# First attention of a graph stack: leaky ReLU split over ScalarE and TensorE, mask added in PSUM

### Which function is being tuned?

```python
h = jnp.maximum(_layernorm(x, axis=-1), 0.0)
# L0: for each node the elementwise maximum over its first 25 neighbours, then a linear layer
x = x + L0(adj, h)
# L1: first attention; the softmax runs over axis 1, the rows i
h1 = h @ W;  s1 = h1 @ a1;  s2 = h1 @ a2
e = leaky_relu(s1[:, :, None] + s2[:, None, :], 0.2)
att = softmax(where(adj > 0, e, -9e15), axis=1)
x = x + elu(att @ h1)
# L2: second attention, softmax over axis -1; L3: two graph convolutions
```

### What does the change do?

The leaky ReLU is written as 0.2 s + relu(0.8 s); of 0.2 s only the part that varies along the softmax is kept. ScalarE computes relu(0.8 (row + column)) from PSUM (`bend`). TensorE adds 0.2 times the rows and the mask (its stored blocks times the identity, which transposes them) in PSUM (`straight`), into psA and psD in turn, two tiles ahead of the values' product. VectorE adds the two, negates and takes the row minimum in one pass. The sum of tile t is inverted behind tile t's own passes, and ScalarE scales tile t's rows in step t. The transposed mask and its copies are gone. VectorE now selects tiles 5 and 6 of graph g+2 inside the first attention, where it had tile 5 there and tile 6 behind the following norm.

```diff
+            def bend(g, t):
+                if t >= 2:
+                    act.wait_ge(score_ready, 16 * g + t - 1)
+                nc.scalar.activation((tmp, hcT)[t % 2][:, :], psC[:, :], ACT.Relu, bias=colneg[:, t:t + 1]).then_inc(bend_sb, 1)
...
-                if left >= 1:
-                    move_maskT(g)
...
+                act.wait_ge(scores_sb, 2 * g + 1)
+                act.sem_inc(act_turn, 1)
+                bend(g, 0)
+                bend(g, 1)
                 for t in range(T):
                     softmax(g, 0, t)
-                    if t >= 1:
-                        scale_rows(g, t - 1)
-                scale_rows(g, T - 1)
+                    if t + 2 < T:
+                        bend(g, t + 2)
+                    scale_rows(g, t)
...
+                if layer == 0:
+                    dve.wait_ge(bend_sb, 8 * g + t + 1)
+                    dve.sem_inc(dve_turn, 1)
+                    dve.wait_ge(line_ps, 8 * g + t + 1)
+                    dve.sem_inc(dve_turn, 1)
+                    V.tensor_tensor_reduce(out=score[:, t % 2, :], in0=(tmp, hcT)[t % 2][:, :], in1=(psA, psD)[t % 2][:, :],
+                                           scale=-1.0, scalar=3e38, op0=ALU.add, op1=ALU.min,
+                                           accum_out=negmax[:, t:t + 1]).then_inc(score_ready, 1)
...
+            def attention1(g, q, ahead):
+                if ahead:
+                    select_pass(g + 2, q, 5, 0)
+                    select_pass(g + 2, q, 6, 0)
+                for t in range(T):
+                    masked(g, 0, t)
+                    if ahead:
+                        select_pass(g + 2, q, 5, t + 1)
+                        select_pass(g + 2, q, 6, t + 1)
+                    if t + 1 < T:
+                        invert_sum(g, t)
...
                 norm(q, left)
-                if left >= 2:
-                    select(g + 2, q, (6,))
                 if left >= 1:
                     reduce(g + 1, 3)
...
+            def straight(g, t):
+                line = (psA, psD)[t % 2]
+                if t == 0:
+                    pe.wait_ge(mask_ready, 3 * g + 1)
+                    pe.sem_inc(pe_turn, 1)
+                    pe.wait_ge(proj_sb, 2 * g + 1)
+                elif t == 1:
+                    pe.wait_ge(scores_sb, 2 * g + 1)
+                else:
+                    pe.wait_ge(score_ready, 16 * g + t - 1)
+                for h in range(2):
+                    nc.tensor.matmul(line[:, COLS[h]], score_w[:, 4, :], hT[:, COLS[h]], start=True, stop=False, skip_group_check=True)
+                for i in range(T):
+                    last = nc.tensor.matmul(line[:, i * P:(i + 1) * P], mask[:, i, t * P:(t + 1) * P], ident_bf[:, :],
+                                            start=False, stop=True, skip_group_check=True)
+                last.then_inc(line_ps, 1)
...
-                pe.wait_ge(maskT_sb, 8 * g + T)
                 project(g, 0)
-                for t in range(T):
+                straight(g, 0)
+                straight(g, 1)
+                for t in range(T):
+                    if t + 2 < T:
+                        straight(g, t + 2)
                     pe.wait_ge(prob_sb, 16 * g + t + 1)
                     pe.wait_ge(gz_ready, 8 * g + t + 1)
```

More of the change, by code:

```diff
@@ L74, in gnn_stack @@
         att_cols = sb("att_cols", [P, 4], F32)
-        score_w = sb("score_w", [P, 4, P], F32)
+        score_w = sb("score_w", [P, 5, P], F32)
         conv_w = sb("conv_w", [P, 4, C], F32)
@@ L102, in gnn_stack @@
         mask = sb("mask", [P, T, N], BF16)
-        maskT = sb("maskT", [P, T, N], BF16)
-        onehot = maskT[:, :, :].bitcast(F16)
+        onehot = sb("onehot", [P, T, N], F16)
         hn = sb("hn", [P, T, C], F32)
@@ L141, in gnn_stack @@
         counts = psC[:, 0:T * KINDS].rearrange("p (t c) -> p t c", t=T)
-        psDb = psD[:, :].bitcast(BF16).rearrange("p (h t i) -> p h t i", h=2, t=T)
         consts_ready = sem("consts_ready")
@@ L154, in gnn_stack @@
         dve_turn = sem("dve_turn")
+        act_turn = sem("act_turn")
         pe_turn = sem("pe_turn")
@@ L184, in gnn_stack @@
         mask_ready = sem("mask_ready")
-        maskT_ps = sem("maskT_ps")
-        maskT_sb = sem("maskT_sb")
+        bend_sb = sem("bend_sb")
+        line_ps = sem("line_ps")
         hn_ready = sem("hn_ready")
@@ L460, in projections @@
                 act.wait_ge(rows_ps, 2 * g + 1 + layer)
-                nc.scalar.mul(rowneg02[:, :], psC[:, :], SLOPE)
+                if layer == 1:
+                    nc.scalar.mul(rowneg02[:, :], psC[:, :], SLOPE)
                 act.wait_ge(columns_ps, 2 * g + 1 + layer)
-                nc.scalar.mul(colneg[:, :], psD[:, 0:T], SLOPE - 1.0).then_inc(scores_sb, 1)
+                nc.scalar.mul(colneg[:, :], psD[:, 0:T], (1.0 - SLOPE, SLOPE - 1.0)[layer]).then_inc(scores_sb, 1)
                 act.wait_ge(proj_ps, 2 * g + 1 + layer)
@@ L486, in scale_rows @@
                 nc.scalar.activation(gz[:, t % 2, :], gn[:, t, :], ACT.Copy, scale=rtotal[:, t:t + 1]).then_inc(gz_ready, 1)
-            def move_maskT(g):
-                for t in range(T):
-                    act.wait_ge(maskT_ps, 8 * g + t + 1)
-                    nc.scalar.copy(maskT[:, :, t * P:(t + 1) * P], psDb[:, t % 2]).then_inc(maskT_sb, 1)
+            def bend(g, t):
+                if t >= 2:
+                    act.wait_ge(score_ready, 16 * g + t - 1)
+                nc.scalar.activation((tmp, hcT)[t % 2][:, :], psC[:, :], ACT.Relu, bias=colneg[:, t:t + 1]).then_inc(bend_sb, 1)
             def move_probT(g, t):
@@ L556, in iteration @@
                     nc.scalar.copy(aggT[:, COLS[h]], psC[:, COLS[h]]).then_inc(aggT_sb, 1)
-                if left == 0:
-                    move_maskT(g)
                 if left >= 1:
@@ L609, in _ @@
             turned = psB[:, 0:HALF].rearrange("p (l a c) -> p l a c", l=2, a=2)
-            score_w_v = score_w[:, :, :].rearrange("p (l a) c -> p l a c", l=2)
-            nc.scalar.mul(score_w_v[:, :, 0, :], turned[:, :, 0, :], -1.0)
+            score_w_v = score_w[:, 0:4, :].rearrange("p (l a) c -> p l a c", l=2)
+            nc.scalar.mul(score_w[:, 0, :], turned[:, 0, 0, :], 1.0 - SLOPE)
+            nc.scalar.mul(score_w[:, 2, :], turned[:, 1, 0, :], -1.0)
+            nc.scalar.mul(score_w[:, 4, :], turned[:, 0, 0, :], SLOPE)
             nc.scalar.copy(score_w_v[:, :, 1, :], turned[:, :, 1, :]).then_inc(score_w_sb, 1)
@@ L747, in head, with leaky, masked @@
                 moments((1, h0[q])).then_inc(norm0_ready, 1)
[L749 to L758, removed]
+            def leaky(g, t):
                 if t >= 2:
-                    dve.wait_ge(score_ready, 16 * g + 8 * layer + t - 1)
+                    dve.wait_ge(score_ready, 16 * g + 8 + t - 1)
                 return step(V.scalar_tensor_tensor(out=(tmp, hcT)[t % 2][:, :], in0=psC[:, :], scalar=colneg[:, t:t + 1],
                                                    in1=rowneg02[:, :], op0=ALU.add, op1=ALU.min))
-            def masked(g, layer, t, made):
+            def masked(g, layer, t, made=None):
                 n = 8 * layer + t
@@ L769, in masked @@
                     dve.sem_inc(dve_turn, 1)
[L770 to L775, removed]
+                if layer == 0:
[7 more added lines that the diff above has]
+                else:
+                    dve.wait_ge(dve_step, made)
+                    V.tensor_tensor_reduce(out=score[:, t % 2, :], in0=(tmp, hcT)[t % 2][:, :], in1=mask[:, t, :],
+                                           scale=1.0, scalar=3e38, op0=ALU.add, op1=ALU.min,
+                                           accum_out=negmax[:, t:t + 1]).then_inc(score_ready, 1)
@@ L777, in attention @@
+            def attention1(g, q, ahead):
                 if ahead:
-                    select_pass(g + 2, q, t_ahead, 0)
-                made = leaky(g, layer, 0)
+                    select_pass(g + 2, q, 5, 0)
+                    select_pass(g + 2, q, 6, 0)
                 for t in range(T):
[L781 to L793, removed]
+                    masked(g, 0, t)
[4 more added lines that the diff above has]
+                        invert_sum(g, t)
@@ L795, in invert_sum, with attention2 @@
+            def attention2(g, q, ahead):
+                if ahead:
+                    select_pass(g + 2, q, 7, 0)
+                made = leaky(g, 0)
+                for t in range(T):
+                    after = leaky(g, t + 1) if t + 1 < T else None
+                    masked(g, 1, t, made)
+                    made = after
+                    if ahead:
+                        select_pass(g + 2, q, 7, t + 1)
             def invert_sum(g, t):
@@ L846, in iteration @@
                 dve.wait_ge(kinds_sb, 8 * g + 8)
-                V.tensor_scalar(flat(mask[:, :, :]), flat(kinds[:, :, :]), 0.0, BIG, ALU.is_le, ALU.mult).then_inc(mask_ready, 1)
```

(17 more changed lines are left out.)

### What does the profiler show before the change?

The page is one execution under the profiler, slowest core; times in us unless marked ns, Lnnn a source line. Parts: engine busy times, 40 slices in busy tenths (PEclk is TensorE's granted clock), DMA queues, the critical chain, the costliest instruction groups (busy, mean ns, idle before and its releaser), DMA issues.

```text
span 1855.0 us, 18800 instructions
## 1 busy us (share of the span) xinstructions
PE 974.2 (53%) x5846; PEld 645.6 (35%) x5862; DVE 1526.6 (82%) x2542; ACT 677.0 (36%) x1118; POOL 1106.0 (60%) x1055
## 2 busy tenths in 40 slices
PE   0000103356744775377644765467645775578477
PEld 0000002144422634164422633254414542545163
DVE  8989956898899988999799989999799736743563
ACT  2000002344433543354433533335433543444343
POOL 0057777776577837783777747784777577750000
PEclk9999857778877786778776887878686888788889
DMA  5223224223522144223522144214421242121000
GB/s 177 83 83 96 85 72 134 60 68 95 168 78 72 44 140 149 55 65 106 169 63 69 43 150 142 62 54 127 155 62 45 80 136 50 49 77 46 0 1 12
DMA packets 95521, 158.73 MB, mean 86 GB/s; under 512 B 20326, under 2 KB 62316, under 8 KB 95340
## 3 DMA queue, kind: packets, MB, share of 16 engines
q1 hardware_dynamic: 62060, 88.62, 14.5%
q0 software_dynamic: 33280, 68.22, 14.2%
HBM read 144.18 MB, written 12.58 MB: 85 GB/s over the span
## 4 chain that ended last, share of the span: by engine, by line
DVE 31%; POOL 23%; issue 20%; PE 17%; ACT 7%; DMA 1%; POOLq 0%; DVEq 0%; ACTq 0%
POOL gath L382 23%; DVE top L699 6%; DVE key L703 5%; PE psB L1127 4%; DVE best L742 4%; DVE score L771 3%; PE psA L1034 2%; DVE stats L660 2%; DVE key L690 2%; PE psA L1093 2%; ACT hn L515 1%; ACT maskT L492 1%; PE psB L1003 1%; DMA gath<-h_rows,order 1%; PE psC L1014 1%
## 5 line engine op out<-in xcount | busy, mean ns | idle before, releaser
L382 POOL DMA_INDIRECT gath<-h_rows,order x976 | 1025.1, 1050 | 514.8 <-issue 295.0
L699 DVE MAX8 top<-key 128x8 f16<-128x1024 f16 x256 | 309.0, 1221 | 8.3 <-DVE key L690 2.4
L742 DVE TENSOR_REDUCE best<-gath 128x128 f32<-128x3200 f32 (+3 forms) x64 | 221.7, 3476 | 60.5 <-DMA gath<-h_rows,order 60.0
L476 ACT ACTIVATE prob<-score,negmax 128x1024 f32<-128x1024 f32 x128 | 147.0, 1148 | 286.4 <-DVE negmax L771 163.9
L703 DVE MATCH_REPLACE8 key<-top,key 128x1024 f16<-128x1024 f16 x204 | 246.1, 1208 | 0.0
L1127 PE MATMUL psB<-prob,gz 128*128 128x512 f32 x256 | 139.0, 675 | 184.2 <-ACT gz L486 184.2
L1003 PE MATMUL psB<-ident,hn 128*128 128x128 f32 x192 | 52.1, 427 | 237.9 <-ACT hn L515 220.7
L1034 PE MATMUL psA<-mask,score 128*128 128x512 bf16 x752 | 165.8, 379 | 4.6 <-ACT score L547 3.7
L515 ACT ACTIVATE hn<-xs,shift,root 128x128 f32<-128x128 f32 x168 | 66.9, 481 | 206.6 <-DVE shift L673 206.6
L1127 PEld LDWEIGHTS psB<-prob,gz 128*128 128x128 f32 x256 | 48.5, 208 | 269.6 <-ACT prob L476 219.5
L1093 PE MATMUL psA<-gn,probT 128*128 128x128 f32 x1024 | 134.4, 289 | 0.0
(11 more groups left out here) (138 smaller groups left out, 1858.4 us busy)
## 6 DMA issues: line engine op xcount, KB each, us to landing
raw<-in_adj_dram SPq DMA_DIRECT2D x64, 512.0 KB, 3.4
kraw<-in_adj_dram SPq DMA_DIRECT2D x64, 512.0 KB, 5.8
gath<-h_rows,order POOLq DMA_INDIRECT x976, 2.5
h<-in_x_dram SPq DMA_DIRECT2D x8, 512.0 KB, 11.3
h_rows<-h SPq DMA_DIRECT2D x8, 512.0 KB, 7.8
xs<-in_x_dram SPq DMA_DIRECT2D x8, 512.0 KB, 4.2
hn<-agg_rows SPq DMA_DIRECT2D x8, 512.0 KB
out_dram<-xs SPq DMA_DIRECT2D x8, 512.0 KB
```

What stands on the lines that cost most here:

```text
L382: return nc.gpsimd.indirect_dma_start(out=dst, out_offset=None, in_=h0_rows[q][:, :], in_offset=bass.IndirectOffsetOnAxis(ap=order[q][:, t ...
L476: nc.scalar.activation(prob[:, t % 2, :], score[:, t % 2, :], ACT.Exp, bias=negmax[:, t:t + 1], scale=-1.0, accum_out=total[:, t:t + 1]).t ...
L699: last_pass[t] = step(V.max(top[q][:, t, eight], keys))
L742: V.tensor_reduce(out=best[:, t, :], in_=rows.rearrange("p (s c) -> p c s", c=C), axis=AX_X, op=ALU.max).then_inc(reduced, 1)
```

### How long did it take before?

| what | value |
|---|---|
| time, median of 3 runs | 1856.12 us (1855.49 to 1856.32) |
| profiled execution: its time, its span | 1857.02 us, 1855.0 us |
| busy: VectorE, GpSimd, TensorE, ScalarE | 82%, 60%, 53%, 36% of the span |
| chain that ended last, by engine | VectorE 31%, GpSimd 23%, issue 20%, TensorE 17%, ScalarE 7% |
| granted TensorE clock, mean; 1150 to 1182 us; 1724 to 1756 us | 0.81; 0.87; 0.83 |
| VectorE busy, 1150 to 1182 us (first attention of graph 4) | 30.78 of 32.00 us |
| last step of the norm starts, column scores start, first attention of graph 4 | 1132.59 us, 1142.61 us |
| selection of tile 6 of graph 6, in the wait for the second attention's scores | 1195.52 us to 1205.86 us |

### What was expected?

VectorE, 82% busy, was taken to bound the steady graphs, with GpSimd's gathers binding only before 650 us and in graph 7's gather. Gains of 6 + 18 + 4 = 28 us gave 1,828 us, range 1,811 to 1,850.

### What happened to the run time?

New time over old: 0.9929, so faster.

The changed kernel took 1845.44 us (median of 8 runs, 1842.23 to 1848.91), the kernel before 1858.02 us beside it (8 runs, 1855.49 to 1867.32). The ratio is 0.9929, 95% interval 0.9911 to 0.9947: 12.6 us or 0.7% faster, where 28 us were forecast.

What follows compares the result with a forecast made beforehand.

Steps and rivals of the forecast that it cites:

- Graphs 2 to 5 keep their gain: Steady graphs: VectorE carries the chain between about 700 and 1,500 us, gathers only before 650 us and in graph 7's gather.
- the start of four graphs wins 18 us: Graph start: VectorE's 18.5 us wait for the first linear layer ends before its selection work does; gain 18 us.
- The selection taken from behind the norm: Behind the norm: tile 6's 10.3 us selection goes, but scores need 10.0 us; gain about 3.5 us instead of 10.
- TensorE becomes the bound of the first attention's loop: First attention's loop: TensorE needs about 4.0 us a tile, against VectorE's 3.65 and the 3.73 us of before.
- the loop hands over 2 us later: End of the loop: last masked tile ends about where it did, two selection passes follow; handover about 2 us later.
- The last graph wins 4 us: Last graph: two slow products of 3.47 us instead of 1.96 avoided, so its loop ends some 4 us earlier.
- The strongest way to be slower: Loop: TensorE at half clock through half of it, about 7.5 us a tile, 1,910 us in all; slower given 0.07.

### Why was the prediction wrong?

The change made the kernel 12.6 us faster (1858.02 to 1845.44 us), and 28 us were predicted; the time lies within the predicted range of 1811 to 1850 us, but only the width of the range put it there. The main cause: the kernel gathers the rows of each graph while VectorE works on the graph before. From the list of rows to the landing of the last one this takes GpSimd 177 to 181 us, the reduction of the last tile and the next list come 24 us behind that (12 us in graph 5), and VectorE's saving can't shorten this cycle of 201 to 204 us. The kernel before ran only 0.1 to 5.9 us a graph above it. With 24 of the 122 gathers of a graph left out in both kernels, the same change is worth 60.9 us (1842.69 against 1781.78 us).

- **Graphs 2 to 5 keep their gain, 24 of the 28 us, since GpSimd's gathers hold only the stretch up to 650 us and the gathers for graph 7.** This step failed: it put the wait for gathered rows in graphs 2 to 5 at nothing. It took the chain of waits for a list of what can bind, but the chain names only what ended last. While the kernel before worked on graph 3, the last rows landed at 1062.9 us and VectorE took them at 1065.3 us: 2.4 us of room in a graph of 205 us. Over graphs 2 to 5 the room was 10.9 us, and they gained 10.0 us. In the changed kernel VectorE waits for the last tile's rows 4.0 to 6.2 us in each of graphs 2 to 5, and its idle time before all these reductions grew from 60.5 to 147.5 us over the whole run. With that last reduction moved behind the next list, the changed kernel took 1828.39 us, 17 us less; the same move in the kernel before won nothing (ratio 1.0009, 0.9987 to 1.0032).
- **Without mask transposes and copies, the start of four graphs wins 18 us.** Right: 16.9 us, and VectorE's wait for the first linear layer fell from 18.5 to 2.1 us. It was given back later in the same graphs.
- **The selection taken from behind the norm wins about 3.5 us a graph, not 10.** Right in size: the second attention's stage lost 14.6 us in four graphs, 3.7 each. But with that selection put back alone the kernel took 1840.75 us, no slower than the changed one: what it wins is waited for at the last gathered tile.
- **TensorE becomes the bound of the first attention's loop at 4.0 us a tile, and the loop hands over 2 us later.** TensorE needs 3.93 us a tile, but it did not hold VectorE: the mask passes came 3.45 to 3.59 us apart in graphs 1 to 5, without a wait for it. The stage got 5.8 us longer over four graphs. That is close to the 8 forecast, but by chance: it contains 10.5 us of waits for gathered rows. With fewer gathers in both kernels it is 6.1 us shorter than before the change. The loop is no loss there.
- **The last graph wins 4 us.** It won 0.1. Its first attention's stage is 2.7 us shorter (56.9 to 54.2): the slow product of the kernel before is gone (one pair of mask passes 5.53 us apart), but the later mask passes are 3.94 us apart instead of 3.73. Its second attention's stage is 2.1 us longer (44.1 to 46.2), which the prediction had at nothing. The matmuls of the scores there ran wholly at half clock (granted 0.50, 1754.3 to 1757.9 us), before only in part (0.77, 1768.1 to 1770.5 us). The kernel before, then the changed kernel, TensorE at that place:

```profile
1768.13 2.42 PE L1014 MATMUL psC<-hT,score_w 128*128 128x512 f32 x4
```

```profile
1754.26 3.65 PE L1019 MATMUL psC<-hT,score_w 128*128 128x512 f32 x4
```

The mean granted clock over that stage was 0.88 of 2.4 GHz before (1764 to 1809 us) and 0.80 after (1751 to 1797 us); both follow a pause of over 9 us on TensorE, so the pause doesn't tell them apart. Without the two fp32 matmuls a tile that add 0.2 times the rows the pause is the same 9.28 us, but these score matmuls take 2.54 us and the stage 44.3 us; what sets the clock apart is not shown. The last graph then took 160.1 us instead of 167.6, and the kernel 1838.06 us. There the added TensorE work costs what the steady graphs hide.

- **The strongest way to be slower is a TensorE at half clock in the loop.** It did not come up. From 1130 to 1175 us of the changed kernel, graph 4's first attention, the granted clock was 0.96, and TensorE was busy for 39.3 of the 45 us (0.87 and 16.2 of 32 us in the kernel before, 1150 to 1182 us).

### What carries over to other kernels?

Before you credit a saving on the busiest engine, find for every other engine how long before it is needed its result is ready, once per period of the loop: that lead is about the most that the saving can bring in that period. Here GpSimd was 60% busy, and VectorE had no wait on it in the steady stretch, and yet its lead was 0.1 to 5.9 us in graphs of 192 to 205 us. When a saved wait turns up again at another engine, look for what that engine's next work is tied to: here one reduction stands ahead of the next list on VectorE, and moving it (17 us) gave more than the change itself had (12.6 us).

### What did the runs show that I had not expected?

Leaving out 24 of 122 gathers a graph brought the kernel before only 18 us, and brought the changed one 64 us: the two limits, VectorE's work and the gathers, lay within a few us of each other in most graphs, and lowering both won more than the two apart.

A gather on GpSimd takes 0.94 us as a rule, but some take much longer beside VectorE's bf16 mask passes: of the 19 gathers of 2.3 us or more in the kernel before, 18 ran beside such a pass, and each of the 18 such passes with a gather beside it had one of them. In the kernel before:

```profile
1174.89 2.57 POOL L382 DMA_INDIRECT gath<-h_rows,order  x1 [0.30 <-issue]
...
1175.05 2.29 DVE L865 TENSOR_SCALAR mask<-kinds 128x8192 bf16<-128x8192 bf16 x1
```

The Trainium skill, page "SBUF — State Buffer", in its note on VectorE blocking DMA in the section "SBUF: two separate sides", says that GpSimd can't write descriptors while VectorE runs an operation in a mode that also takes the ports that the two engines share. This pair of rows agrees, with 2.57 us against 0.94; no run here took the mask pass away. The second attention's mask passes, which read two tensors in SBUF, go with slow gathers too: the 52 gathers beside them took 1.91 us in the median, against 0.94 us for the 97 beside the first attention's, which read one tensor in SBUF and one in PSUM.
